# Four gated blocks with cross-attention: the fourth attention's maxima and the order of all engines

**Profile.** How to read it: one execution, slowest core, us unless ns; L and a number is a source line. 1 busy time by engine, 2 the same in 40 slices (tenths; PEclk the granted TensorE clock), 3 DMA queues, 4 the chain that set the end, 5 groups by cost and what they waited for, 6 DMA issues and landing times.

```text
span 125.2 us, 2491 instructions; the slowest of 8 cores (123.3 to 125.2 us)
## 1 busy us (share of the span) xinstructions
PE 111.2 (89%) x841; PEld 95.0 (76%) x841; DVE 87.1 (70%) x357; ACT 64.9 (52%) x241; POOL 37.0 (30%) x66
## 2 busy tenths in 40 slices
PE   6689999999999999987794999999999995989770
PEld 4359789899999999986463665889999872679550
DVE  1360487599473856577999579964999999854652
ACT  4032799783217405544572379963333139975420
POOL 5530042032106937114800214450100015541130
PEclk9995999999999999999999999999999999999999
DMA  3799999991000000000000000000000000000001
GB/s 103 113 298 327 310 309 323 352 328 54 5 0 0 0 0 5 0 0 0 3 8 0 0 0 0 3 0 5 0 0 0 5 3 0 0 0 0 0 0 42
DMA packets 2388, 8.12 MB, mean 65 GB/s; under 512 B 507, under 2 KB 1224, under 8 KB 1992
## 3 DMA queue, kind: packets, MB, share of 16 engines
q1 hardware_dynamic: 2232, 7.77, 20.0%
q10 hardware_dynamic: 144, 0.20, 0.6%
HBM read 7.84 MB, written 0.13 MB: 64 GB/s over the span
## 4 chain that ended last, share of the span: by engine, by line
PE 49%; DVE 23%; ACT 12%; issue 7%; POOL 4%; DMA 3%; POOLq 0%; ACTq 0%; DVEq 0%
PE psum_S L426 18%; PE psum_O L426 16%; ACT pr L1023 7%; PE psum_T L426 5%; PE psum_T L434 5%; DMA pack_base<-in_w_base 3%; POOL rstd L1171 2%; PE psum_X L426 2%; ACT pr L1015 2%; DVE x L1436 2%; DVE th L1666 2%; DVE mx L1462 2%; DVE hT L1679 2%; PE psum_X L560 2%; DVE stat L1394 1%
## 5 line engine op out<-in xcount | busy, mean ns | idle before, releaser
L1171 POOL TENSOR_TENSOR rstd<-ve,half 128x1 f32<-128x1 f32 x16 | 9.1, 568 | 50.5 <-DVE ve L1402 50.5
L1189 POOL TENSOR_TENSOR pr<-pr,ri 128x308 f32<-128x308 f32 x18 | 12.8, 715 | 25.4 <-DVE ri L1488 25.2
L1462 DVE TENSOR_REDUCE mx<-psum_S 128x4 f32<-128x308 f32 x24 | 11.0, 471 | 8.1 <-PE psum_S L426 8.0
L426 PE MATMUL psum_S<-xT,pack_top 128*128 128x128 f32 x120 | 16.3, 279 | 0.0
L426 PE MATMUL psum_O<-B,pT 128*128 128x128 f32 (+1 forms) x120 | 16.0, 277 | 0.0
L426 PEld LDWEIGHTS psum_O<-B,pT 128*128 128x128 f32 (+1 forms) x120 | 14.7, 192 | 0.1
L426 PEld LDWEIGHTS psum_S<-xT,pack_top 128*128 128x128 f32 x120 | 14.7, 192 | 0.0
L1031 ACT ACTIVATE pT<-psum_T 128x512 f32<-128x512 f32 (+1 forms) x18 | 9.5, 549 | 5.5 <-PE psum_T L434 5.5
L426 PE MATMUL psum_S<-A,xT 128*128 128x308 f32 x32 | 10.5, 429 | 1.7 <-ACT xT L1004 0.9
L1023 ACT ACTIVATE pr<-psum_S,mx 128x77 f32<-128x77 f32 x32 | 10.1, 348 | 1.1 <-DVE mx L1462 1.1
L434 PE MATMUL psum_T<-pack_base,pr 128*128 128x128 f32 (+1 forms) x60 | 9.3, 279 | 0.8 <-ACT pT L1031 0.4
(11 more groups left out here) (271 smaller groups left out, 265.1 us busy)
## 6 DMA issues: line engine op xcount, KB each, us to landing
pack_top<-in_w_top SPq DMA_DIRECT2D x1, 1736.0 KB, 21.9
pack_top<-in_w_top SPq DMA_DIRECT2D x1, 1116.0 KB, 13.0
pack_top1b<-in_w_top1b SPq DMA_DIRECT2D x1, 1024.0 KB, 15.7
pack_ff<-in_w_ff SPq DMA_DIRECT2D x1, 768.0 KB, 8.6
pack_tern<-in_w_tern SPq DMA_DIRECT2D x1, 768.0 KB, 16.7
...
```

The lines of the kernel that those rows point to most:

```text
L426: return pe.matmul(out, stationary, moving, start=start, stop=stop, skip_group_check=True)
L1171: inc(pool.tensor_tensor(rstd[:, t:t + 1], ve[:, t:t + 1], half[:, :], ALU.pow), "rstd_ready")
L1189: inc(pool.tensor_tensor(p, p, inv, ALU.mult), f"normed_{k}_pool")
L1462: last = dve.tensor_reduce(mx[:, t, heads], s, AX.X, ALU.max, negate=True)
```

**Old kernel.**

| | before |
|---|---|
| time, median of 3 runs | 127.2 us (126.93 to 128.24) |
| profiled execution, its time | 128.1 us |
| its span on the slowest core | 125.2 us (cores: 123.3 to 125.2) |
| TensorE busy | 111.2 us (89%) |
| VectorE busy | 87.1 us (70%) |
| ScalarE busy | 64.9 us (52%) |
| GpSimd busy | 37.0 us (30%) |
| chain that ended last | TensorE 49%, VectorE 23%, ScalarE 12%, issue 7%, GpSimd 4%, DMA 3% |

**Computes.**

```python
q, k, v = x @ Wq.T, ctx @ Wk.T, ctx @ Wv.T            # split into 16 heads of 8
p = softmax((q @ k.T) / sqrt(8))                      # per head, over 77 context rows
out = concat_heads(p @ v) @ Wo.T
```

**Modification.** In A3 three quarters (1, 2, 3) in place of two (1, 3) are treated as SUBTRACTED: VectorE subtracts each head's maximum from the scores on the way from the bank to `pr`, ScalarE runs one exponential over the 308 columns, and VectorE sums them. A quarter that is not SUBTRACTED gets four exponentials of 77 columns, with the maximum as bias and the sum taken along. ORDER is new over its whole length; WARM and all steps themselves stay.

```diff
-SUBTRACTED = {"A0": (1, 3), "A2": (1, 3), "A3": (1, 3)}
+SUBTRACTED = {"A0": (1, 3), "A2": (1, 3), "A3": (1, 2, 3)}
 LATE = ("A1", "A3", "F3")
...
 ORDER = """
-cT g.picks d.cstats d.cstats d.cstats g.ctx d.ctx d.centre A0.stats:0 v0 A0.stats:0 A0.stats:1 c.cT A0.stats:0
-A0.stats:1 A0.rstd:0 A0.stats:1 A0.xT:0 A0.rstd:1 A0.norm:0 d.masks k0 A0.norm:1 A0.cxT:0 d.masks c.k0 A0.xT:1 a0 a1
-c.a0 a2 c.a1 a3 c.a2 A0.s0:0 c.a3 A0.cxT:1 A0.s1:0 A0.m0:0 d.masks A0.s3:0 A0.e0:0 A0.m1:0 d.masks A0.s2:0 A0.e0:0
...
-A3.stats:0 F2.w1:1 A3.s3:0 F2.w0:1 A3.s0:0 A3.stats:0 A3.m1:0 F2.o0:1 A3.stats:0 A3.m0:0 F2.o0:1 A3.rstd:0 A3.m3:0
-F2.o1:1 A3.m0:0 A3.m1:0 A3.e0:0 F2.o1:1 A3.m3:0 A3.s2:0 A3.e0:0 F2.res:1 A3.stats:1 A3.xT:1 A3.e3:0 A3.m2:0 A3.cxT:1
-A3.stats:1 A3.i0:0 A3.e1:0 A3.m2:0 A3.stats:1 A3.s0:1 A3.i3:0 A3.e2:0 A3.rstd:1 A3.i1:0 A3.s1:1 A3.n0:0 A3.e2:0
-A3.m0:1 A3.i3:0 A3.i1:0 A3.m0:1 A3.m1:1 A3.n1:0 A3.s2:1 A3.e0:1 A3.i2:0 A3.m1:1 A3.e0:1 A3.n2:0 A3.pa:0 A3.m2:1
-A3.n3:0 A3.s3:1 A3.e1:1 A3.m2:1 A3.ca:0 A3.i0:1 A3.i1:1 A3.pb:0 A3.n0:1 A3.e2:1 A3.m3:1 A3.pc:0 A3.out:0 A3.i1:1
-A3.m3:1 A3.cb:0 A3.n1:1 A3.out:0 A3.e3:1 A3.ob:0 A3.e2:1 A3.i3:1 A3.ob:0 A3.cc:0 A3.i3:1 A3.i2:1 A3.n3:1 A3.n2:1
-A3.pa:1 A3.oc:0 A3.ca:1 A3.pb:1 A3.res:0 A3.pc:1 F3.stats:0 F3.xT:0 A3.out:1 F3.stats:0 F3.cxT:0 F3.stats:0 A3.out:1
...
+cT d.cstats d.cstats d.cstats g.ctx d.ctx A0.stats:0 A0.stats:0 A0.stats:1 k0 A0.stats:0 d.centre c.cT A0.rstd:0
+A0.stats:1 A0.stats:1 A0.rstd:1 A0.norm:0 A0.xT:0 d.masks c.k0 g.picks v0 A0.cxT:0 A0.norm:1 A0.xT:1 a0 a1 c.a0 a2
+A0.s0:0 c.a2 A0.cxT:1 a3 c.a1 A0.m0:0 A0.s2:0 c.a3 A0.e0:0 A0.s1:0 A0.m2:0 A0.e0:0 d.masks A0.gate:0 d.masks A0.m1:0
...
+A3.s1:0 F2.w1:1 A3.s3:0 A3.stats:0 F2.w0:1 A3.s0:0 A3.stats:0 A3.m3:0 A3.rstd:0 F2.o0:1 A3.m0:0 F2.o0:1 A3.m0:0
+A3.m1:0 F2.o1:1 A3.e0:0 A3.m3:0 F2.o1:1 A3.m1:0 A3.s2:0 A3.e0:0 F2.res:1 A3.stats:1 A3.xT:1 A3.m2:0 A3.cxT:1 A3.e3:0
+A3.stats:1 A3.i0:0 A3.s0:1 A3.m2:0 A3.e1:0 A3.stats:1 A3.i3:0 A3.s2:1 A3.rstd:1 A3.e2:0 A3.m0:1 A3.s1:1 A3.n0:0
+A3.i1:0 A3.m0:1 A3.s3:1 A3.i3:0 A3.i1:0 A3.e0:1 A3.i2:0 A3.n1:0 A3.m1:1 A3.n3:0 A3.e0:1 A3.pa:0 A3.i2:0 A3.m2:1
+A3.n2:0 A3.ca:0 A3.m1:1 A3.i0:1 A3.m2:1 A3.e1:1 A3.pb:0 A3.n0:1 A3.m3:1 A3.e2:1 A3.out:0 A3.i1:1 A3.cb:0 A3.pc:0
+A3.m3:1 A3.out:0 A3.i1:1 A3.i2:1 A3.e3:1 A3.ob:0 A3.n1:1 A3.cc:0 A3.i2:1 A3.ob:0 A3.i3:1 A3.n2:1 A3.pa:1 A3.i3:1
+A3.n3:1 A3.oc:0 A3.ca:1 A3.pb:1 A3.res:0 A3.pc:1 F3.stats:0 A3.cb:1 F3.xT:0 A3.out:1 F3.stats:0 F3.stats:0 F3.cxT:0
...
```

More of the change, by code:

```diff
@@ L85 @@
 ORDER = """
-cT g.picks d.cstats d.cstats d.cstats g.ctx d.ctx d.centre A0.stats:0 v0 A0.stats:0 A0.stats:1 c.cT A0.stats:0
-A0.stats:1 A0.rstd:0 A0.stats:1 A0.xT:0 A0.rstd:1 A0.norm:0 d.masks k0 A0.norm:1 A0.cxT:0 d.masks c.k0 A0.xT:1 a0 a1
-c.a0 a2 c.a1 a3 c.a2 A0.s0:0 c.a3 A0.cxT:1 A0.s1:0 A0.m0:0 d.masks A0.s3:0 A0.e0:0 A0.m1:0 d.masks A0.s2:0 A0.e0:0
-A0.m1:0 c.v0 A0.gate:0 A0.m2:0 A0.e1:0 A0.gate:0 A0.m3:0 A0.e2:0 A0.s0:1 A0.i0:0 A0.i1:0 A0.n0:0 A0.e2:0 A0.m3:0
-A0.s1:1 A0.i1:0 c.tanh A0.m0:1 A0.e3:0 A0.n1:0 A0.up:0 A0.m1:1 A0.e0:1 b2 A0.m1:1 A0.tanh:0 A0.up:0 A0.e0:1 b1
@@ L141 @@
-F3.scale:1 F3.res:1
+cT d.cstats d.cstats d.cstats g.ctx d.ctx A0.stats:0 A0.stats:0 A0.stats:1 k0 A0.stats:0 d.centre c.cT A0.rstd:0
+A0.stats:1 A0.stats:1 A0.rstd:1 A0.norm:0 A0.xT:0 d.masks c.k0 g.picks v0 A0.cxT:0 A0.norm:1 A0.xT:1 a0 a1 c.a0 a2
+A0.s0:0 c.a2 A0.cxT:1 a3 c.a1 A0.m0:0 A0.s2:0 c.a3 A0.e0:0 A0.s1:0 A0.m2:0 A0.e0:0 d.masks A0.gate:0 d.masks A0.m1:0
+A0.s3:0 A0.e2:0 d.masks A0.m1:0 A0.e2:0 A0.s0:1 A0.m3:0 c.v0 A0.gate:0 A0.m3:0 A0.e1:0 A0.m0:1 A0.s1:1 A0.e3:0 A0.i1:0
+A0.tanh:0 A0.up:0 A0.i2:0 A0.m1:1 A0.up:0 A0.e0:1 A0.i1:0 A0.i0:0 A0.m1:1 b3 A0.n0:0 A0.e0:1 A0.silu:0 b1 A0.n1:0 c.b3
@@ new lines @@
+A0.i3:0 b2 A0.e1:1 A0.n2:0 A0.i3:0 c.b1 A0.i0:1 A0.silu:0 b0 c.b2 A0.pa:0 A0.n3:0 c.b0 A0.s3:1 A0.i1:1 A0.ca:0 A0.pb:0
+A0.m3:1 bTa A0.cb:0 A0.m3:1 A0.s2:1 c.tanh c.bTa bTb A0.e3:1 A0.gate:1 c.bTb A0.i3:1 A0.gate:1 A0.m2:1 A0.out:0
+A0.i1:1 A0.tanh:1 A0.n1:1 A0.out:0 d.wsum A0.e2:1 A0.up:1 A0.n0:1 A0.silu:1 A0.e2:1 A0.oa:0 A0.i3:1 d.wsum bTc A0.up:1
+c.bTc d.wsum A0.oa:0 A0.pc:0 A0.silu:1 wmean A0.ob:0 A0.cc:0 A0.i2:1 d.wmean A0.ob:0 A0.n2:1 d.wmean A0.n3:1 A0.oc:0
+A0.pa:1 A0.res:0 A0.pb:1 F0.stats:0 A0.ca:1 A0.out:1 F0.stats:0 A0.cb:1 F0.stats:0 A0.out:1 F0.rstd:0 A0.oa:1
@@ new lines @@
+F0.norm:0 d.t1 A0.pc:1 A0.oa:1 A0.cc:1 F0.xT:0 A0.ob:1 F0.cxT:0 A0.ob:1 ctc A0.oc:1 c.ctc F0.h1:0 A0.res:1 F0.logits:0
+F0.stats:1 F0.h2:0 F0.pick:0 F0.pick:0 F0.h0:0 F0.pick:0 F0.exp:0 d.wq3 F0.h0:0 d.biases F0.stats:1 d.sim2 F0.scale:0
+F0.h2:0 F0.pick:0 d.t1 F0.pickT:0 k2 d.t0 F0.h1:0 F0.cpick:0 d.t2 F0.h3:0 F0.stats:1 F0.rstd:1 F0.k1:0 F0.k0:0 F0.k2:0
+g.ident F0.norm:1 F0.r0:0 v2 d.t0 F0.h3:0 F0.r0:0 F0.r1:0 F0.k3:0 c.temp F0.xT:1 c.v2 F0.out:0 F0.r1:0 F0.r2:0 F0.o0:0
+g.v2q0 F0.scale:0 F0.cxT:1 F0.r3:0 F0.o0:0 c.k2 g.units F0.r2:0 F0.logits:1 d.wq3 d.t2 F0.o1:0 F0.o1:0 g.v2q1 F0.r3:0
@@ new lines @@
+F0.o2:0 d.t0 g.v2q2 F0.o2:0 F0.pick:1 F0.o3:0 F0.pick:1 g.k2q0 F0.exp:1 F0.o3:0 F0.h0:1 g.k2q1 F0.res:0 F0.h1:1
+F0.scale:1 A1.stats:0 F0.pick:1 F0.h2:1 simnorm F0.h3:1 d.simd F0.scale:1 A1.stats:0 g.simn F0.pick:1 F0.h2:1
+A1.stats:0 F0.h0:1 F0.pickT:1 g.v2q3 F0.h1:1 d.simn F0.cpick:1 F0.h3:1 g.k2q2 F0.out:1 d.t1 F0.k1:1 F0.k3:1 g.k2q3
+F0.k0:1 F0.r1:1 F0.k2:1 F0.r0:1 A1.xT:0 w2a F0.r3:1 A1.rstd:0 F0.r0:1 d.simn w2a A1.cxT:0 d.simn F0.r2:1 F0.o0:1
+F0.r1:1 F0.r2:1 F0.o0:1 d.simn c.w2a F0.o1:1 A1.s:0 F0.o1:1 A1.max:0 F0.r3:1 F0.o2:1 A1.max:0 F0.o2:1 A1.exp:0 F0.o3:1
@@ new lines @@
+F0.o3:1 A1.pT:0 F0.res:1 A1.cpT:0 A1.scale:0 d.simn A1.xT:1 A1.stats:1 w2c A1.cxT:1 A1.stats:1 A1.stats:1 A1.s:1
+A1.scale:0 c.w2c A1.rstd:1 A1.out:0 A1.max:1 w2b A1.max:1 A1.res:0 w3sim A1.exp:1 F1.stats:0 A1.pT:1 F1.stats:0
+A1.scale:1 w2b F1.stats:0 d.wq3 A1.cpT:1 F1.rstd:0 c.w3sim d.t2 k3 A1.scale:1 A1.out:1 F1.norm:0 c.k3 w3mid A1.res:1
+g.k3q0 F1.norm:0 c.w3mid F1.stats:1 F1.norm:0 g.k3q1 F1.stats:1 f3q0 F1.norm:0 F1.stats:1 F1.norm:0 F1.rstd:1
+F1.norm:0 c.f3q0 F1.xT:0 f3q1 g.k3q2 F1.norm:1 F1.cxT:0 F1.gu0:0 g.k3q3 c.f3q1 F1.norm:1 f3q2 F1.tanh:0 F1.norm:1
@@ new lines @@
+F1.norm:1 F1.gu1:0 F1.norm:1 w3a F1.silu:0 w3a F1.norm:1 F1.silu:0 F1.xT:1 F1.gu0:1 F1.cxT:1 c.w3a F1.silu:0 F1.tanh:1
+w3c F1.silu:0 F1.silu:0 F1.gu1:1 F1.silu:0 c.w3c F1.silu:1 c.w2b F1.silu:0 F1.silu:1 F1.hT:0 F1.chT:0 F1.silu:1
+F1.out:0 w3b F1.res:0 F1.silu:1 A2.stats:0 w3b F1.silu:1 A2.stats:0 F1.silu:1 F1.hT:1 A2.stats:0 F1.silu:1 A2.rstd:0
+A2.xT:0 A2.norm:0 F1.chT:1 F1.out:1 A2.cxT:0 c.w3b A2.q:0 F1.res:1 f3q3 A2.stats:1 A2.cq:0 c.f3q2 A2.stats:1 A2.s0:0
+A2.stats:1 c.f3q3 A2.rstd:1 A2.s1:0 A2.m0:0 A2.s3:0 A2.norm:1 A2.e0:0 A2.m1:0 A2.xT:1 A2.s2:0 A2.m3:0 A2.cxT:1 A2.e0:0
@@ new lines @@
+A2.m1:0 A2.q:1 A2.m3:0 A2.e1:0 A2.s0:1 A2.m2:0 A2.cq:1 A2.e3:0 A2.i0:0 A2.i1:0 A2.n0:0 A2.e2:0 A2.i3:0 A2.s3:1 A2.i1:0
+A2.m0:1 A2.e2:0 A2.n1:0 A2.s1:1 A2.i3:0 A2.e0:1 A2.i2:0 A2.n3:0 A2.pa:0 A2.n2:0 A2.e0:1 A2.m1:1 A2.s2:1 A2.m1:1
+A2.ca:0 A2.pb:0 A2.m3:1 A2.e1:1 A2.out:0 A2.i0:1 A2.m3:1 A2.cb:0 A2.n0:1 A2.pc:0 A2.m2:1 A2.e3:1 A2.out:0 A2.i1:1
+A2.cc:0 A2.ob:0 A2.e2:1 A2.i1:1 A2.i3:1 A2.ob:0 A2.n1:1 A2.e2:1 A2.i3:1 A2.oc:0 A2.n3:1 A2.pa:1 A2.i2:1 A2.res:0
+A2.n2:1 A2.pb:1 F2.stats:0 A2.ca:1 F2.stats:0 F2.stats:0 F2.rstd:0 A2.out:1 A2.cb:1 F2.norm:0 A2.pc:1 F2.xT:0 A2.out:1
@@ new lines @@
+F2.cxT:0 A2.cc:1 A2.ob:1 F2.gate:0 A2.ob:1 F2.cgate:0 F2.route:0 A2.oc:1 F2.route:0 F2.g0:0 F2.route:0 A2.res:1
+F2.gu8:0 F2.route:0 F2.stats:1 F2.route:0 F2.g0:0 F2.stats:1 F2.route:0 F2.t2:0 F2.stats:1 F2.route:0 F2.u0:0
+F2.rstd:1 F2.route:0 F2.t0:0 F2.v2:0 F2.u0:0 F2.route:0 F2.norm:1 F2.v0:0 F2.xT:1 F2.g1:0 F2.cxT:1 F2.route:0 F2.v0:0
+F2.gate:1 F2.u1:0 F2.cgate:1 F2.route:0 F2.route:1 F2.g1:0 F2.route:0 F2.route:1 F2.route:0 F2.g0:1 F2.route:1 F2.t1:0
+F2.route:0 F2.route:1 F2.v2:0 F2.u0:1 F2.route:1 F2.route:0 F2.route:1 F2.g0:1 F2.route:0 F2.route:1 F2.v1:0 F2.u1:0
@@ new lines @@
+F2.t0:1 F2.gu8:1 F2.route:1 F2.route:0 F2.route:1 F2.g1:1 F2.route:0 F2.route:1 F2.v1:0 F2.t2:1 F2.combT:0 F2.g1:1
+F2.ccombT:0 F2.route:1 F2.v0:1 F2.out:0 F2.t1:1 F2.sp0:0 F2.u0:1 F2.route:1 F2.w0:0 F2.sp1:0 F2.u1:1 F2.route:1
+F2.w1:0 F2.o0:0 F2.route:1 F2.o0:0 F2.route:1 F2.v2:1 F2.route:1 F2.o1:0 F2.v2:1 F2.route:1 F2.o1:0 F2.v1:1 F2.u1:1
+F2.route:1 F2.res:0 F2.combT:1 F2.sp1:1 F2.v0:1 F2.ccombT:1 F2.v1:1 A3.xT:0 F2.out:1 A3.cxT:0 F2.sp0:1 A3.stats:0
+A3.s1:0 F2.w1:1 A3.s3:0 A3.stats:0 F2.w0:1 A3.s0:0 A3.stats:0 A3.m3:0 A3.rstd:0 F2.o0:1 A3.m0:0 F2.o0:1 A3.m0:0
@@ new lines @@
+A3.n3:1 A3.oc:0 A3.ca:1 A3.pb:1 A3.res:0 A3.pc:1 F3.stats:0 A3.cb:1 F3.xT:0 A3.out:1 F3.stats:0 F3.stats:0 F3.cxT:0
+A3.out:1 F3.rstd:0 A3.cc:1 F3.all:0 F3.late:0 A3.ob:1 F3.q:0 A3.ob:1 F3.square:0 F3.floor:0 A3.oc:1 F3.pick:0
+F3.pick:0 F3.downT:0 F3.pick:0 A3.res:1 F3.pick:0 F3.stats:1 F3.stats:1 F3.base:0 F3.stats:1 F3.rstd:1 F3.cdownT:0
+F3.rn:0 F3.xT:1 F3.late:1 F3.cxT:1 F3.exp:0 F3.all:1 F3.out:0 F3.q:1 F3.pick:1 F3.square:1 F3.scale:0 F3.pick:1
```

(2 more changed lines are left out.)

**Estimate beforehand.** The prediction took the wait for the context's normalisation at the start and ScalarE in the fourth attention to decide, with TensorE busy nearly throughout to about 55 us. Sum: 127.2 - 0.8 - 0.4 = 126.0 us, range 124.8 to 127.5.

**After the run.** The kernel now needs 1.2% less time.

| | before | changed |
|---|---|---|
| time, median of 4 runs each | 127.06 us (126.69 to 128.24) | 125.84 us (125.59 to 126.10) |
| ratio, 95% interval | | 0.9879 (0.9846 to 0.9912) |
| profiled execution: time, span of the slowest core | 128.1, 125.2 us | 125.77, 124.0 us |
| spans of the eight cores | 123.3 to 125.2 us | 121.2 to 124.0 us |

The kernel is 1.2% faster by the ratio, 1.0% by the medians, and the prediction of 126.0 us was 0.2 us off. Its terms were not all so good, as will be seen.

The account below looks back on a forecast made before the run.

Parts of the forecast that it names:

- The start: Context's normalisation up to the fold of the query weights: GpSimd's cast put behind the three rstds gains 0.8 us, handed on by TensorE.
- The blocks between: Reordering between the start and the fourth attention: moves single steps by tenths, in both directions; counted as nothing.
- The fourth attention: A3: ScalarE loses about 2.0 us over two tiles, VectorE gains some 1.4 us and becomes the limit; 0.4 us counted.
- The strongest way to be slower: Start and fourth attention: TensorE waits or sits at low clock, overfull VectorE delays exponentials 0.5 us; 127.7 us; over 1% slower 0.13.

**Why the prediction hit the time, and which of its terms did not.**

The change lets VectorE subtract the maxima in a third quarter of A3's scores, and reorders all engines. The forecast was 126.0 us, by 0.8 us from the start and 0.4 us from A3. Measured were 125.84 us against 127.06, ratio 0.9879 (0.9846 to 0.9912).

**The start: right.** It was forecast that GpSimd's cast of 1.04 us holds up the context's normalisation, that moving it is worth 0.8 us, and that TensorE hands the lead on. With the cast moved alone the kernel took 127.15 us against 127.58, ratio 0.9955, which is 0.4 to 0.6 us; in the median of the eight cores A3, the fourth attention, began 0.9 us earlier. In the changed kernel A3 began 0.8 us earlier. So the lead was sized well where it arises, and a part of it is not in the time.

**The blocks between: right.** Nothing was counted for their reordering. A3 began at 97.4 us with the moved cast alone and at 97.5 us with the whole new order.

**The fourth attention: the term of 0.4 us, mis-sized, and for a wrong reason.** It was forecast that ScalarE loses 2 us, that VectorE becomes full and that most isn't seen. VectorE did become full (5.00 of 5.00 us between 104 and 109 us, 4.36 before). But with the third quarter and the new order of A3 and of the feed-forward part behind it, F3, on the old start the kernel took 126.57 us against 127.58, ratio 0.9894, which is 1.0 us by the medians and 1.3 by the ratio, and not 0.4. **The main cause of the gain is that the third quarter and the new order of A3 work together.** Neither does it alone. The third quarter in the old order gave nothing: 127.71 us against 127.58, ratio 1.0006. There ScalarE was done 1.0 us sooner, but quarter 2 was still summed behind quarter 3, and GpSimd's last normalisation ended 13.5 us after A3's first scores, as before (13.4). The new order with two quarters was slower than the kernel before: 128.76 us against 127.25, ratio 1.0105, as TensorE stood 1.68 us for a score bank that ScalarE's exponentials held. Together, a subtraction empties that bank early, all scores of tile 1 come in one lot, quarter 2 is summed ahead of quarter 3, and the normalisation ends after 11.9 us; TensorE's last transpose of tile 1's probabilities ends 13.15 us after the first scores in place of 14.45. That both halves are needed is shown; which of the steps of the new order does how much is read from the timeline and was not tested apart, nor whether some other order would bring as much with two quarters.

**What the forecast didn't see: another 1.4 us gained in A3 and 1.4 us lost again in F3.** Before, tile 1's last attention matmuls stood behind 12 dummy matmuls and the transpose for tile 0's routing in F3; the new order puts them ahead, and the add of A3's output to tile 1's x comes 3.1 us after the probabilities in place of 4.5. But dummies and routing then stand ahead of tile 1's next transpose, which starts 1.58 us after the add. From the add to the last output it takes 6.35 us in place of 5.0. This comes from the order alone: with the new order and two quarters it was 3.1 and 6.35 us too. Without the dummies 6.1 us were left, since the transpose then waited for the bank that it shares with the routing, and since on four of the eight cores the granted clock was 0.72 on average between 114 and 120 us (6.2 to 6.7 us there, 5.8 us on the two cores that stayed at 1.00). With the transpose put first as well, 5.5 us, and the kernel took 124.19 us against 127.25, ratio 0.9739.

**Why the sum fits all the same: in part by luck.** Start 0.8 and A3 with F3 1.3 us make 2.1 us, and in the median core of the two profiled executions VectorE's last write did end 2.3 us earlier (120.06 for 122.32 us). The time fell by 1.2 us (medians) to 1.5 us (ratio). Two things are seen to stand between that and the lead in the median core, and the forecast had a term for neither. First, the output's transfer: from VectorE's last write to the end of the span it took 2.0 us on all eight cores before, and 2.5 to 2.8 us on five of the eight in the changed kernel. In these five a packet of 16 KB on the queue that loads instructions started 0.3 to 0.4 us ahead of the write's end and took 1.1 to 1.5 us; on the other three, and on all eight before, there was none at that point, and the transfer took 2.0 us. So the median span fell by 1.6 us only, from 124.3 to 122.7 us. Second, the time is the slowest core's. In the profiled execution of the changed kernel the two slowest cores had a granted clock of 0.57 and 0.58 from 8 to 12 us, the other six 1.00; these two ended tile 1's first attention at 34.2 and 34.6 us, the others at 32.3 to 33.6 us. Before, three cores had 0.60 to 0.63 there, the slowest among them; why the slowest core is 1.3 us behind the median core in the changed kernel's execution and 0.9 us in the other is not shown beyond this. In its four runs the changed kernel's cores with a granted clock of 0.995 and more had spans of 122.0 us in the median, those under 0.99 had 123.6 us, and one of these was the slowest each time. The forecast's too small term for A3 made up for both. The strongest way to be slower that it named had TensorE sit at the low clock at the start, which two cores did in that execution and three before, and VectorE, overfull, delay the next exponentials by 0.5 us. VectorE was full, but the last exponential ended 10.95 us after A3's first scores in place of 12.3.
